# Runs of three constant products on TensorE between the products of part one of a graph network

### What does this kernel compute?

```python
h = relu(layernorm(x)); x = x + gcn(relu(gcn(relu(gcn(h))))) @ Wl + bl     # L0: three hops, part one
h = relu(layernorm(x)); x = x + gin(h, edge_attr_128)                    # L1: mean hop, two batch norms
h = relu(layernorm(x)); x = x + message_passing(h)                       # L2: six steps
h = relu(layernorm(x)); x = x + tanh(gcn(h)) @ W2 + b2                   # L3
# gcn(h): h = h @ W; msg = h[src] * norm; out = segment_sum(msg, dst) + b
```

### What does the change do?

The tensor engine's stream gets a helper, spin(k), that issues three products of io_a and io_b into PN, with no wait and no semaphore; nobody reads what they write. It does so in slots after number 4, except slots 36 and 37. It is called ahead of the transposes (from slot 6), of both products, of the rows' product and of each iteration's transposes and products. In slot 38 a wait on free_out stands ahead of the first of them: it says that DVE has read PN.

```diff
--- before.py
+++ after.py
@@ -864,14 +864,25 @@
                 for b in range(2):
                     hop.pe_prod(pe, i, b)
 
+            def spin(k):
+
+                if k > HIST_SLOTS and k not in (GAP[1], GAP[1] + 1):
+                    for _ in range(3):
+                        nc.tensor.matmul(PN[:, 0:4 * DG], io_a[:, :], io_b[:, :], start=True, stop=True)
+
             pe.wait_ge(ones_set, 1)
             histogram(HIST[0])
             for k, sl in enumerate(slots):
                 s = sl.step
                 ahead = HIST[s + 1] if s + 1 < HIST_SLOTS else ()
+                if k == GAP[1] + 2:
+                    pe.wait_ge(free_out, 1)
+                if k > HIST_SLOTS + 1:
+                    spin(k)
                 for b in range(2):
                     turn(s, b)
                 histogram(ahead[0:8])
+                spin(k)
                 for b in range(2):
                     prod(s, b, 0)
                 histogram(ahead[8:16])
```

### What did one profiled run look like?

The page is one execution under the profiler, slowest core; times in us unless marked ns, Lnnn a source line. Parts: engine busy times, 40 slices in busy tenths (PEclk is TensorE's granted clock), DMA queues, the critical chain, the costliest instruction groups (busy, mean ns, idle before and its releaser), DMA issues. The chain is left out here.

```text
span 3727.7 us, 53510 instructions
## 1 busy us (share of the span) xinstructions
PE 2579.1 (69%) x11598; PEld 1685.7 (45%) x11598; DVE 2283.9 (61%) x8624; ACT 1998.6 (54%) x4312; POOL 1493.0 (40%) x1590
## 2 busy tenths in 40 slices
PE   5588777776567679999981115888888888840454
PEld 2355445554444545554441113556555565630343
DVE  6456777677776533333344425988788787878332
ACT  2588778555536435555544435655665655556110
POOL 6376763443324500000000002655555455635676
PEclk8799888888778889999995557888889888975666
DMA  4567455445455533333337664544444444349222
GB/s 101 155 190 216 140 153 151 135 131 152 135 143 156 152 107 135 135 135 135 135 121 237 221 195 148 169 141 145 150 148 142 148 147 137 109 143 300 72 72 62
DMA packets 548707, 549.48 MB, mean 147 GB/s; under 512 B 59897, under 2 KB 390890, under 8 KB 548399
## 3 DMA queue, kind: packets, MB, share of 16 engines
q1 hardware_dynamic: 490962, 441.21, 37.5%
q0 software_dynamic: 53264, 105.38, 10.2%
q10 hardware_dynamic: 4316, 1.13, 0.1%
HBM read 272.64 MB, written 279.69 MB: 148 GB/s over the span
## 5 line engine op out<-in xcount | busy, mean ns | idle before, releaser
L287 POOL DMA_INDIRECT h_G<-step_tab,row_i x588 | 565.1, 961 | 504.3 <-PE h_P L332 183.4
L287 POOL DMA_INDIRECT h_G<-msg_tab,row_i x294 | 284.6, 968 | 434.0 <-DVE h_M L307 185.9
L344 DVE TENSOR_TENSOR_SCAN h_T<-keep,h_T,h_P 128x384 f32<-128x384 f32 (+3 forms) x308 | 351.3, 1140 | 57.7 <-PE h_P L332 31.2
L807 PE MATMUL a_PA<-a_H,w 128*128 128x512 f32 x504 | 278.7, 684 | 96.6 <-ACT a_H L963 94.2
L252 ACT ACTIVATE d_NR<-d_X,d_ln_nm,d_ln_rs 128x128 f32<-128x128 f32 x784 | 311.7, 481 | 49.7 <-DVE d_ln_nm L235 49.7
L1512 DVE TENSOR_SCALAR b_Y<-b_BP,col 128x512 f32<-128x512 f32 x148 | 109.9, 742 | 355.9 <-PE b_BP L1466 355.9
L335 PE MATMUL h_P<-ident,h_M 128*128 128x128 f32 x490 | 101.7, 359 | 319.1 <-DVE h_M L315 251.8
L1466 PE MATMUL b_BP<-b_Z,w 128*128 128x512 f32 x592 | 266.3, 592 | 0.0
L1494 ACT ACTIVATE b_Z<-b_BQ,bn 128x512 f32<-128x512 f32 x148 | 115.0, 777 | 257.4 <-PE b_BQ L1458 257.1
L335 PEld LDWEIGHTS h_P<-ident,h_M 128*128 128x128 f32 x490 | 79.2, 188 | 359.3 <-DVE h_M L315 156.3
L1554 POOL TENSOR_TENSOR b_d<-b_d,neghalf 128x1 f32<-128x1 f32 x1 | 0.6, 566 | 593.7 <-DVE b_d L1545 593.7
(11 more groups left out here) (343 smaller groups left out, 6565.8 us busy)
## 6 DMA issues: line engine op xcount, KB each, us to landing
b_HI<-hin_tab SPq DMA_DIRECT2D x148, 256.0 KB, 2.7
y_tab<-b_Y SPq DMA_DIRECT2D x148, 256.0 KB, 2.0
x_tab<-a_X SPq DMA_DIRECT2D x112, 256.0 KB
hin_tab<-a_HI SPq DMA_DIRECT2D x112, 256.0 KB
d_Y<-y_tab SPq DMA_DIRECT2D x98, 256.0 KB, 3.5
d_X<-x_tab SPq DMA_DIRECT2D x98, 256.0 KB, 3.8
a_XR<-in_x SPq DMA_DIRECT2D x97, 256.0 KB, 4.1
out_rows<-d_O SPq DMA_DIRECT2D x97, 256.0 KB
```

Source lines behind the costliest of these rows:

```text
L287: pool.indirect_dma_start(out=G[b][:, j, :], out_offset=None, in_=self.table[:, :], in_offset=bass.IndirectOffsetOnAxis(ap=row_i[:, t + j: ...
L344: nc.vector.tensor_tensor_scan(T[b][:, 0:nt * P], keep[:, bass.ds(t * P, nt * P)], PH[b][:, 0:nt * P], T[1 - b][:, w - 1:w], ALU.mult, ALU ...
L807: nc.tensor.matmul(PA[b][:, 0:nt * P], w[:, :], h[b][:, 0:nt, :].rearrange("p t d -> p (t d)"), start=True, stop=True).then_inc(done, 1)
```

### How long did it take before?

| what | before |
|---|---|
| median of 3 runs | 3725.65 us |
| profiled execution: time / span | 3729.66 / 3727.7 us |
| mean granted TensorE clock | 0.818 |
| PE busy | 2579.1 us (69%) |
| DVE busy | 2283.9 us (61%) |
| ACT busy | 1998.6 us (54%) |
| POOL busy | 1493.0 us (40%) |

### What happened to the run time?

New time over old: 1.0051, so slower.

The kernel with the runs takes 3741.19 us (median of 8, 3736.93 to 3753.11) against 3724.08 us before (median of 8, 3719.72 to 3726.57). The ratio is 1.0051, 95% interval 1.0039 to 1.0062: slower by 0.5%. That is 17 us between the medians and 19 us by the ratio.

What follows compares the result with a forecast made beforehand. It took part one as bound by a relay between PE, ACT and DVE, slowed by PE's low clock. 40 us gained from the clock less 27 us of delay gave 13 us faster: 3713 us, range 3680 to 3755.

Steps and rivals of the forecast that it cites:

- The size and the placing of the runs: Part one: 335 runs, about 0.5 us each, 165 us of PE; at a wait's start a run shortens the gap without splitting it.
- The clock rises, not to full: Part one: the granted clock rises to about 0.93, not 1.00, and some 25 of 50 low stretches go.
- At 1.6 us each, 40 us: Part one: some 25 low stretches go, each giving back 1.6 us of kernel time, 40 us in all.
- 27 us to stay: Runs where PE had no wait cost 80 us; two thirds vanish in later waits or ACT's own work, 27 us stay.
- The strongest way to slower: Clock stays where it was; added products delay the relay in each of 56 slots by 0.6 us: 34 us more, 3759 us.
- the 1.64 us: One slot of part one: four products take 3.52 us at the low clock, their twins 1.88 us, while ACT waits.

### Why was the prediction wrong?

The prediction was 13 us faster: 40 us back from a raised clock, 27 us lost to runs ahead of products that were ready. The kernel became 17 us slower between the medians (0.51%). The main cause: in the third hop and the mean hop of part one (slots 47 to 53 and 56 to 62) the work goes from PE to ACT and DVE and back, and each run ahead of a ready product is added to that relay. With the runs in slots 46 to 62 alone the kernel was 0.50% slower (0.32 to 0.69), which is nearly all of the change's 0.51%; with the runs in slots 5 to 45 alone it was 0.11% slower (-0.03 to 0.25), which can't be told from nothing.

Below, the other stages of part one are the dense and edge steps (slots 5 to 21), the first hop (22 to 35) and the second hop (38 to 44). A run is three of the added products, one behind the other. Low time is the time in which the granted clock is 0.50, and a low stretch is one piece of it. A row of a stretch shows its length, the busy time of PE, PEld, DVE, ACT and POOL, the granted clock, the DMA share and GB/s.

**The size and the placing of the runs: right.** 335 runs of 0.5 us were forecast. The trace has three products in 0.66 us including the last one's 0.33 us latency, so 0.17 us from one start to the next, and at the low clock 0.33 us (1.15 to 1.19 us for three). The Trainium skill, "TensorE: Matmul & The Clock Gate", section "Wait — 56ns, not 53.3ns?", gives N / 2.4 GHz and some 2.5 ns between starts at the high clock and N / 1.2 GHz at the low one, which for 392 columns is an estimate of 0.166 and 0.327 us; the trace agrees.

**The clock rises, not to full: right in kind, too high in size.** Half of the low stretches, 25 of 50, were to go, and 0.93 to be reached. Part one had 62 low stretches before and 50 after; over the five stages low time went from 321 to 231 us, 28%, and the clock from 0.85 to 0.89. It rose most in the first and second hop (0.86 and 0.85 to 0.92) and not at all in the dense and edge steps (0.96). In the third hop it went from 0.74 to 0.78 only: PE's longest gap there was 7.4 us before and 6.9 us after.

**"At 1.6 us each, 40 us": the step that failed.** The shorter products were taken as a shorter kernel, on the strength of one slot of the first hop. PE did get its time back: the 428 products of 512 columns that carry the dense work took 214.1 us in place of 246.7. But that slot's length doesn't follow the clock. Here is a slot of the first hop before, at 0.83, and one after, at 1.00:

```profile
482.55:502.24 19.69, 14.59 (x71) 10.04 (x71) 14.82 (x74) 15.26 (x41) 13.21 (x15) 0.83 0.50 151
486.79:506.46 19.67, 16.53 (x104) 11.73 (x103) 14.82 (x75) 15.38 (x41) 13.01 (x15) 1.00 0.52 152
```

With six products a run the clock was 1.00 all through this hop, the twelve slots between its first and its last took 19.7 to 19.9 us, and the stage 272.8 us against 271.2 before. The one stage that got shorter is the second hop, by 8.9 us with all runs and by 10.5 us with the runs in slots 5 to 45. So what the raised clock gave the kernel, net of the runs in the same stage, is some 10 us and not 40.

**"27 us to stay": near in size, partly by luck.** It was a third of 80 us, for the runs ahead of the slot's first transposes, of the second product and of the rows' product. Those runs alone, 167 of them, cost 26 us (0.73%); the other 168, where PE had mostly waited, cost 4 us, 0.12%, within its interval of nothing. But no row stood behind the third, and 9 us of the 26 arose in the first hop, which all runs together leave as it was. In the mean hop the two halves part clearly: 197.6 us and 183.2 us against 186.3 before. Its slots show what the runs cost there. One slot before, two after:

```profile
1249.57:1276.89 27.32, 18.44 (x108) 14.37 (x107) 15.82 (x51) 14.04 (x38) 13.84 (x14) 0.88 0.52 156
1228.28:1256.57 28.29, 21.16 (x132) 16.05 (x131) 15.89 (x52) 14.15 (x38) 13.41 (x14) 0.94 0.54 154
1256.57:1286.79 30.22, 23.09 (x132) 17.52 (x131) 15.88 (x52) 14.26 (x38) 13.29 (x14) 0.89 0.48 141
```

and one with the 168 runs where PE had mostly waited:

```profile
1255.67:1282.98 27.31, 20.06 (x123) 15.27 (x122) 15.87 (x51) 14.03 (x38) 13.35 (x14) 0.94 0.54 156
```

At the clock of before all runs cost a slot 2.9 us, at a higher clock still 1.0 us; the runs at waits cost it nothing, and the higher clock that they bring gives it nothing (27.31 us). With the other 167 runs alone a slot of this kind took 28.0 us at 0.88 and 30.0 us at 0.83.

The relay of the mean hop, from the products that end one iteration to ACT's rows in the next, is this before, in the first of these slots (timeline: start, duration):

```profile
1254.97 0.55 PE L353 MATMUL h_P<-ident,h_T 128*128 128x128 f32 x3 [0.45 <-DVE h_T L344]
1255.35 1.04 PE L800 MATMUL a_PA<-ident,a_NR 128*128 128x128 f32 x8
...
1257.01 1.98 PE L807 MATMUL a_PA<-a_H,w 128*128 128x512 f32 x4 [0.62 <-ACT a_H L963]
...
1268.28 1.87 ACT L1010 ACTIVATE a_R<-h_P,inv_end 128x128 f32<-128x128 f32 x7
```

and this after, in the slot of 30.22 us:

```profile
1261.96 0.55 PE L353 MATMUL h_P<-ident,h_T 128*128 128x128 f32 x3 [0.45 <-DVE h_T L344]
1262.34 1.15 PE L871 MATMUL n_P<-io_b,io_a 128*128 128x392 bf16 x3
...
1263.28 1.91 PE L800 MATMUL a_PA<-ident,a_NR 128*128 128x128 f32 x8
...
1264.99 1.05 PE L871 MATMUL n_P<-io_b,io_a 128*128 128x392 bf16 x3
...
1265.88 1.88 PE L807 MATMUL a_PA<-a_H,w 128*128 128x512 f32 x4
...
1278.04 1.87 ACT L1027 ACTIVATE a_R<-h_P,inv_end 128x128 f32<-128x128 f32 x7
```

Counted from the first row, the transposes start 0.38 us later before and 1.32 us after, the first product 2.04 and 3.92 us, ACT's rows 13.31 and 16.08 us. The two runs are at over 1 us each, and the transposes at 1.91 us in place of 1.04, because the clock fell to 0.50 as the first run started:

```profile
1261.00:1262.00 1.00, 0.55 (x5) 0.32 (x4) 0.90 (x1) 0.45 (x2) 0.00 (x0) 1.00 1.07 322
1262.00:1263.00 1.00, 1.00 (x6) 0.64 (x7) 0.58 (x1) 1.00 (x5) 0.00 (x0) 0.68 0.25 73
1263.00:1264.00 1.00, 1.00 (x6) 0.91 (x5) 0.81 (x2) 0.46 (x2) 0.00 (x0) 0.50 0.31 96
```

(the granted clock is the third number from the end). An added run at 1258.15 us, ahead of PE's wait, had not kept it up. The slot of the kernel before has as much low time, but not at this place. Only 31 of the 335 runs took over 0.95 us, so most of them held PE for 0.5 us and not for 1 us. The engines that wait for PE show the same over the whole stage (total, times, longest). Before:

```profile
POOL h_G L287 <- DVE h_M L313: 57.7, 8, 10.3
DVE a_X L1182 <- PE a_P L829: 49.0, 14, 7.7
```

After:

```profile
POOL h_G L287 <- DVE h_M L313: 71.2, 10, 12.7
DVE a_X L1199 <- PE a_P L829: 61.4, 15, 10.0
```

DVE waits 12 us more for the rows' product and POOL 14 us more for messages, and the stage is 12 us longer. In the third hop DVE's wait for the rows' product rose from 33.7 to 42.1 us, and the stage by 8.1 us.

**The strongest way to slower** was that the clock stays down and each of 56 slots loses 0.6 us, 3759 us, itself above the stated range. The clock did rise in part, and the loss isn't even over the slots: it is 11.7 / 7 = 1.7 us a slot in the mean hop, 1.2 in the third and nothing in the first. With the 167 runs placed where PE had work the clock did stay down, and the time came near, 3753.8 us.

**What stays open.** The two halves of the runs (where PE had waited, and where it had its next product) don't add up: each lengthened the first hop (by 10.5 and 8.7 us in their traces) and both together by 0.5 us. The slots show where that time is. Of the twelve slots between its first and its last, 12 and 10 have the clock at 0.83 with one half and with the other, and take 20.3 to 20.5 us. With all runs only two are at 0.83 and take 20.4 us; the others, at 0.91 or 1.00, take 19.2 to 19.9 us. Before, a slot at 0.83 took 19.7 to 20.1 us. So in this hop the runs go with a longer slot where the clock is low and with none where it is higher; that the clock is the cause isn't shown, since no run held it fixed. And the profiled execution with all runs ends only 4.8 us later than before, the median 17 us; where the other executions lose the rest, no trace shows.

### What carries over to other kernels?

A busier PE at a higher clock is worth only what the wait that ends last in that stage gives for it; before filling gaps, ask which stage gets shorter if PE's products cost nothing more. The kernel before can tell: full slots of its first hop took 19.7 us at a clock of 0.91 and 19.7 to 20.1 us at 0.83, so the 1.64 us by which four products got longer there could hardly come back as kernel time. Filler belongs only where the next instruction isn't ready: there 168 runs cost 0.12%, which can't be told from nothing, and ahead of ready products 167 runs cost 0.73%. Where filler follows a fall of the clock it takes up to twice its length, as 31 of the 335 runs did. Filler at the start of a long gap doesn't divide the gap.

### What did the runs show of the hardware?

The clock can be held up by filler. With six products a run, the granted clock was 1.00 (2.4 GHz) through the dense and edge steps, the first hop and the second hop, 660 us, where it had been 0.85 to 0.96; with three products it was 0.92 to 0.96 there. With three products of one column, the same count of instructions, it was 0.86 in the first hop, as without. The Trainium skill, "TensorE: Matmul & The Clock Gate", section "What's actually happening", says that the array runs at 1.2 GHz unless recent activity releases it to 2.4 GHz; the traces agree, as the first hop had 0.86 without the runs and 0.92 with them. At the low clock a run of three products took 1.15 to 1.19 us in most cases, at the high clock 0.66 us.
